# Attention B: other row tiles are turned in blocks by the vector engine

### What is the reference?

```python
q = (x @ Wq + bq).reshape(B, T, H, HD).transpose(0, 2, 1, 3)
k = (x @ Wk + bk).reshape(B, T, H, HD).transpose(0, 2, 1, 3)
v = (x @ Wv + bv).reshape(B, T, H, HD).transpose(0, 2, 1, 3)
...
score = jnp.einsum('bhqd,bhkd->bhqk', q, k) / jnp.sqrt(jnp.float32(HD))
attn = jax.nn.softmax(score, axis=-1)
out = jnp.einsum('bhqk,bhkd->bhqd', attn, v)
out = out.transpose(0, 2, 1, 3).reshape(B, T, E)
return out @ Wo + bo
```

### What was edited?

The steps whose tile is turned in blocks are given as a list. A count of blocks replaces the divisions by four in the waits, and the order of the DMA queue's work (copies of parts of q, moves of blocks, loads and stores of whole batches) follows the list. The number of block tiles a batch stays eight.

```diff
-        EVERY = 4
+        BLOCKS = (8, 11, 14, 17, 20, 22, 25, 28)
 
         def by_pe(g):
 
-            return g % EVERY != 0
+            return g not in BLOCKS
+
+        def blocks_to(i, g):
+
+            return len(BLOCKS) * i + sum(b < g for b in BLOCKS)
...
             def move_blocks(i, g):
 
                 u, _, _, hh, t = step_of(g)
-                sp.wait_ge(blocks_turned, G // EVERY * i + g // EVERY + 1)
+                sp.wait_ge(blocks_turned, blocks_to(i, g) + 1)
...
-                n = g // EVERY
+                n = blocks_to(0, g)
                 sp.dma_start(blocks_out[n, :, :], blocks_t[:, :]).then_inc(blocks_stored, 16)
-                sp.wait_ge(blocks_stored, 16 * (G // EVERY * i + n + 1))
+                sp.wait_ge(blocks_stored, 16 * (blocks_to(i, g) + 1))
...
-                copy_part(i, 0, 0)
-                move_blocks(i, 0)
-                copy_part(i, 1, 0)
-                move_blocks(i, 4)
-                copy_part(i, 0, 1)
-                copy_part(i, 1, 1)
-                move_blocks(i, 8)
+                for c in range(HALVES):
+                    for pair in range(2):
+                        copy_part(i, pair, c)
+                move_blocks(i, BLOCKS[0])
...
-                move_blocks(i, 12)
-                move_blocks(i, 16)
+                for g in BLOCKS[1:4]:
+                    move_blocks(i, g)
                 if before:
                     sp.wait_ge(f.xn_stored, 16 * i)
                     sp.sem_inc(f.xn2_free, 1)
-                for g in range(20, G, EVERY):
+                for g in BLOCKS[4:]:
                     move_blocks(i, g)
...
-                    pe.wait_ge(blocks_moved, 16 * NB * (G // EVERY * i + STEPS_U // EVERY * (u + 1)))
+                    if u > 0:
+                        pe.wait_ge(blocks_moved, 16 * NB * blocks_to(i, STEPS_U * (u + 1)))
...
-                if not (isinstance(i, int) and G * i + g == 0):
-                    dve.wait_ge(blocks_stored, 16 * (G // EVERY * i + g // EVERY))
+                if not (isinstance(i, int) and i == 0 and g == BLOCKS[0]):
+                    dve.wait_ge(blocks_stored, 16 * blocks_to(i, g))
```

More of the change, by code:

```diff
@@ L1860, in exps @@
                 elif g >= 2:
-                    act.wait_ge(blocks_turned, G // EVERY * i + (g - 2) // EVERY + 1)
+                    act.wait_ge(blocks_turned, blocks_to(i, g - 2) + 1)
                 act.activation(prob[:, g % 2, :], ring_s.view(key), ACT.Exp, bias=shift[:, g:g + 1],
@@ L2319, in two_layers @@
                                    scores, batch_start, from_pool["f1"], const_loaded, 80, entry)
-            attention_b(nc, entry, nc.dram_tensor("prob_blocks", [T * H // 4, P, S], F32).ap(), ident, gate,
+            attention_b(nc, entry, nc.dram_tensor("prob_blocks", [T, P, S], F32).ap(), ident, gate,
                         last_scatter, from_pool["f1"][1])
```

### What does the profiler show before the change?

One profiled execution on the slowest core, in us unless ns is written; L12 is line 12 of the kernel. 1 busy time (PEld: TensorE's weight loads), 2 busy tenths in 40 slices (PEclk: granted clock), 3 DMA queues, 4 the chain that ended last, 5 costly groups with the idle time before them and its releaser, 6 DMA issues. The chain is left out here.

```text
span 3321.3 us, 52699 instructions
## 1 busy us (share of the span) xinstructions
PE 3097.1 (93%) x17808; PEld 2475.7 (75%) x17808; DVE 2110.5 (64%) x3650; ACT 1376.8 (41%) x2540; POOL 1126.8 (34%) x1050
## 2 busy tenths in 40 slices
PE   7999989999999998899898898988979999999997
PEld 6778768888888887555555555555558888888886
DVE  5776657745555555878768787687747745555553
ACT  2434333334344333536445364464623334434432
POOL 1212110015777776220302303123010015767765
PEclk9999989999999999999999999999979999999999
DMA  2211132233454453314324243241332234454453
GB/s 64 76 63 38 51 115 84 87 114 88 96 114 99 96 119 74 105 59 132 88 89 126 63 133 92 79 138 58 121 114 94 84 108 90 96 118 96 96 117 45
DMA packets 246935, 309.00 MB, mean 93 GB/s; under 512 B 21056, under 2 KB 204864, under 8 KB 246848
## 3 DMA queue, kind: packets, MB, share of 16 engines
q1 hardware_dynamic: 197696, 240.72, 22.9%
q0 software_dynamic: 49152, 67.14, 11.8%
HBM read 173.57 MB, written 117.44 MB: 88 GB/s over the span
## 5 line engine op out<-in xcount | busy, mean ns | idle before, releaser
L1161 ACT ACTIVATE f_act_out<-f_bank_g 128x512 f32<-128x512 f32 x384 | 229.4, 597 | 905.6 <-PE f_bank_g L94 905.5
L1316 DVE TENSOR_TENSOR f_h<-f_bank_u,f_act_out 128x512 f32<-128x512 f32 x384 | 265.3, 691 | 381.1 <-ACT f_act_out L1161 176.4
L94 PE MATMUL f_bank_o<-f_w_high,f_h_high 128*128 128x256 f32 x1536 | 433.0, 282 | 5.9 <-DVE f_h_low L1321 5.9
L94 PE MATMUL f_bank_o<-f_w_low,f_h_high 128*128 128x256 f32 x1536 | 432.1, 281 | 0.0
L94 PE MATMUL f_bank_o<-f_w_high,f_h_low 128*128 128x256 f32 x1536 | 432.1, 281 | 0.0
L94 PE MATMUL f_bank_g<-f_xt_high,f_w_high 128*128 128x512 f32 x768 | 312.1, 406 | 14.2 <-DVE f_w_low L1012 10.9
L2145 DVE TENSOR_REDUCE b_row_shift<-b_bank_s 128x1 f32<-128x1024 f32 x256 | 310.5, 1213 | 22.9 <-PE b_bank_s L1981 21.5
L1862 ACT ACTIVATE b_prob<-b_bank_s,b_row_shift 128x1024 f32<-128x1024 f32 x256 | 284.5, 1111 | 74.5 <-DVE b_row_shift L2145 74.3
L94 PE MATMUL f_bank_g<-f_xt_high,f_w_low 128*128 128x512 f32 x768 | 301.0, 392 | 0.0
L94 PE MATMUL f_bank_g<-f_xt_low,f_w_high 128*128 128x512 f32 x768 | 300.5, 391 | 0.0
L1110 POOL DMA_INDIRECT f_tok<-xn,f_take_from x256 | 261.3, 1021 | 115.3 <-issue 59.8
(11 more groups left out here) (242 smaller groups left out, 6703.5 us busy)
## 6 DMA issues: line engine op xcount, KB each, us to landing
prob_blocks<-b_blocks_t SPq DMA_DIRECT2D x64, 512.0 KB, 2.6
f_tok<-xn SPq DMA_DIRECT2D x32, 512.0 KB, 4.5
f_raw<-in_L_ffn_Wg SPq DMA_DIRECT2D x32, 512.0 KB, 4.3
f_raw<-in_L_ffn_Wu SPq DMA_DIRECT2D x32, 512.0 KB, 5.5
f_raw<-in_L_ffn_Wd SPq DMA_DIRECT2D x32, 512.0 KB, 7.6
b_prob_t<-prob_blocks SPq DMA_DIRECT2D x128, 128.0 KB, 2.9
a_x<-in_x SPq DMA_DIRECT2D x8, 1024.0 KB, 5.6
x<-a_x SPq DMA_DIRECT2D x8, 1024.0 KB, 4.5
```

The source lines that it names most:

```text
L94: ins = pe.matmul(out, a(k), b(k), start=(first and n == 0), stop=(last and n == total - 1))
L1161: act.activation(act_out[:, f % 2, :], g_bank[f % 2][:, :], ACT.Gelu).then_inc(gelu_done[f % 2], 1)
L1316: dve.tensor_tensor(h[:, f % 2, :], u_bank[f % 2][:, :], act_out[:, f % 2, :], ALU.mult)\
```

### How long did it take before?

| | |
|---|---|
| time, median of 3 runs | 3324.55 us (3324.27 to 3325.03) |
| the profiled execution's own time | 3323.26 us |
| its span | 3321.3 us |
| TensorE (PE) busy | 3097.1 us, 93% |
| vector engine (DVE) busy | 2110.5 us, 64% |
| ScalarE (ACT) busy | 1376.8 us, 41% |
| block transpose, L2162, 64 of them | median 1234 ns, first at 1357.0 us, last at 2398.7 us |
| store of a block tile, 512 KB, issue to landing | median 2.6 us |
| one of its four reads, 128 KB, issue to landing | median 2.9 us |

### What was predicted before the run?

In attention B the vector engine was taken as the limit in a batch's first ten steps, TensorE from step 10. -0.8 - 1.6 + 1.1 = -1.3 us a batch, eight batches, about -10.5 us: 3314 us, 8 in 10 between 3304 and 3325.

### Faster or slower?

Slower: a run takes 1.0% more time than it did.

| | before | after |
|---|---|---|
| time, median | 3324.79 us (3324.27 to 3325.36, 4 runs) | 3360.87 us (3354.17 to 3361.65, 4 runs) |
| ratio, 95% interval | | 1.0104 (1.0087 to 1.0122) |
| span of the profiled execution | 3321.3 us | 3352.2 us |
| mean granted clock of TensorE | 0.984 | 0.979 |
| row maximum of step 0 to that of step 31, batch 3 | 93.66 us | 97.17 us |

The kernel took 36 us more after the change; 3314 us was forecast, with 3304 to 3325 as the range. Batches are counted from 0 to 7. The profiled execution after the change was the fastest of the four (3354.2 us); the other three, at about 3361 us, had a mean granted clock of 0.977, so the trace shows 31 of the 36 us.

What follows compares the result with a forecast made beforehand.

Steps and rivals of the forecast that it cites:

- The deadline: Step 18, sums of unit 1: the last block's way takes 10.7 us against TensorE's 9.6, so some 1.1 us waiting a batch.
- then 0.2 us, the store 2.7 us: Last block of unit 1: after 3.6 us to be done, 0.2 us, store 2.7, three issues 1.3, landing 2.9.
- the way to the other side: Units 1 and 2: whole-batch transfers slow the store to 5 us, both deadlines missed by 3 us, about 3334 us; slower 0.10.
- The gain of 0.8 us a batch: First ten steps: blocks 0 and 4 each swap a 1.23 us vector-engine transpose for a 0.69 us copy; 0.8 us after coupling.
- The term for TensorE: Steps 9 to 29: eight instead of six steps without TensorE's transposes, 0.79 us each, 1.6 us a batch gained.
- just about fits: Unit 2, block 22, sums at step 26: longer steps between, so its deadline is just about met.

### Why was the prediction wrong?

**The main cause.** A step begins one tile of 128 query rows, and eight tiles form a unit. The units are counted from 0, and the sums of unit 1 start at step 18, once all its tiles are turned. They now wait for tile 14, which is turned in blocks three steps before them and has to go to DRAM and back. With block 14 alone taken out of the changed kernel it took 3321.4 us instead of 3360.9, and step 18 fell from 7.0 to 2.3 us. The 4.7 us are a wait of 3.6 us and 1.1 us for matmuls at the lower clock after it (a sum took 1.11 us instead of 0.64). Over the eight batches step 18 is 32 us longer with block 14 than without; the spans before and after the change differ by 31 us.

**The deadline was seen, its size was wrong.** The prediction counted 10.7 us from the start of step 15's scores to the last byte of tile 14, against 9.6 us until the sums, and so 1.1 us of waiting a batch. That is what the kernel does where tile 14's own store is undisturbed: in batches 0 and 7, where that store took 2.7 us, the waits at step 18 were 1.6 and 1.25 us, and with the whole-batch load and store issued ahead of block 8 it was 1.24 us in the middle batches too. The failed step is "then 0.2 us, the store 2.7 us": it took the time of an undisturbed store, put what stands ahead of tile 14 in the buffer and in the queue at nothing, and looked only at tile 14's own way. In batch 3 the same way took 13.4 us (1818.71 to 1832.13). The transpose waited 0.9 us for the one buffer of turned blocks, the store was issued 0.8 us after the transpose instead of 0.2, behind tile 11's four reads, and it took 3.5 us instead of 2.7. With the load and the store moved ahead these three were 0, 0.2 and 2.7 us and the way took 10.9 us. What held the buffer and the queue was tile 11: its store goes out right behind the load of x and the store of xn, and its read-back was issued 8.1 us after it instead of 2.7. Before the change the slow store was that of tile 12 (5.2 us), and the sums came five steps after it was turned.

The prediction named this as the way to the other side (both deadlines missed by 3 us, because the whole-batch transfers slow the store to 5 us) and held it unlikely, though the trace before already showed the slow store behind the same two transfers. Its price of 3334 us doesn't follow from its own terms: -0.8 - 1.6 + 3 + 3 is 3.6 us a batch, 29 us in all, which gives 3353 us. One deadline missed by 3 us in all eight batches gives 3329 us. The way to the other side was priced too low as well.

The Trainium skill (DMA: Bandwidth & Descriptors, section Queues, rings and completion order) says that each DMA engine consumes the descriptors of one ring in order. The trace fits that: a store issued 1.6 us after a 1 MB store had its read-back issued after 8.1 us, an undisturbed one after 2.7 us. No run here separates the order in the queue from a bandwidth that the transfers share.

**The clock was left out.** After a wait of 3.6 us the granted clock averaged 0.65 to 0.76 over step 18, between its levels of 1.2 and 2.4 GHz; in two of the middle batches the next step was slow as well (0.83 and 0.79), and these batches were 1.6 to 2.0 us longer up to step 31. After waits of 1.25 and 1.6 us in batches 7 and 0 it stayed at 1.00. With tile 13 turned in blocks instead of tile 14 the delay was split into a wait at step 16 and one at step 18, and the kernel took 1.0065 times the time of the one before the change instead of 1.0104 times. In three of the six middle batches (2.5 to 2.7 us and then 1.0 to 1.1 us) the clock stayed at 1.00 and the sum took its normal 0.64 us; in the other three the wait at step 16 (2.5 to 3.3 us) was followed by 0.57 to 0.67 over 4 us. The Trainium skill (TensorE: Matmul & The Clock Gate, section HAM oscillation) describes this pattern, a DMA wait after which the next work starts at the lower clock; the trace agrees, with 1.11 us for a 0.64 us matmul.

**The gain of 0.8 us a batch (two x 0.54 us, less some coupling) for taking blocks 0 and 4 away was not there.** Doing that part alone gave 3322.8 us against 3323.5, and from the first row maximum of a middle batch to the eleventh 27.6 us both ways (in batch 0 it was 30.9 us instead of 29.8). The vector engine does save 0.5 us, and then waits 0.45 us for ScalarE's half of a q or k part. A nearly full vector engine was read as the only limit, while ScalarE's chain ended 0.05 us behind it.

**The term for TensorE was right where nothing covered it.** A step without TensorE's transposes was to save 0.79 us. Without block 14 most middle batches took 92.8 us from step 0 to 31, and with block 22 taken away as well 93.6 us. In the time of the whole kernel this doesn't show (3321.4 and 3321.6 us).

**That unit 2 "just about fits" holds for six of eight batches.** The last block of unit 2 is block 22, and its sums start at step 26. In batches 0 and 7 TensorE waited 2.7 and 1.6 us there. With block 22 taken away too, those waits are gone. The undisturbed store was the wrong term here as well: the stores of blocks 20 and 22 took 3.4 and 3.9 us in batch 0 and 4.1 and 3.7 us in batch 7, and 2.7 us each in a middle batch. Why they are longer in these two batches isn't shown. Batch 0 is also quicker from step 23 to 26 (8.4 us instead of 9.7), so its deadline comes earlier. In batch 0 the lower clock followed (0.60 over the next 4 us). Batch 0 took 97.2 us instead of 92.1 up to step 31, with the middle batches' transfers absent.

**The sum.** From the first row maximum to step 31 the eight batches took 777.8 us instead of 748.0, and the stretches between them 306.0 instead of 302.7: 33.1 us. Behind attention B 2.7 us are given back and ahead of it 0.5 us are lost, which leaves the 30.9 us between the spans.

**Still open.** In the 43 us between two batches the granted clock is sometimes 0.96 instead of 1.00, which costs 1.6 us each: in 2 of 7 such stretches before, 4 after the change, 5 without block 14, 1 without blocks 14 and 22. The low clock lies in the first 4 to 5 us after one wait of TensorE at step 34, where the vector engine has to empty the bank of the sums. In the kernel before it was 0.57 from 1728.33 to 1732.33, and 1.00 at the same place of the next batch (1866.32 to 1870.32). That wait is equally long with the low clock and without it (2.4 us, after batch 0 2.1 us), so its length alone doesn't decide. The stretch after batch 0 had the low clock in all five kernels in which that batch waited for block 22, and in none of the other three; with one trace of each kernel that is a hint and no proof. What decides was not tried. It is also why the three slower runs after the change, at a clock of 0.977, can't be broken down further.

### What carries over to other kernels?

A tile that goes through DRAM and back has a deadline, and its chain begins at the oldest transfer ahead of it in the queue and at the buffer that it shares, not at its own turn. Add up the chain with what is really in the queue in that part of the loop, and look for the slowest store of its kind in the trace, not the median. Before work is moved off an engine that looks full, see which engine's result it will wait for next: a gain ends where the second chain stands.

### What had not been expected of the hardware

A wait of 3.6 us cost TensorE 4.7 us up to the end of the step, and 0.3 us more in the next one. In the eight traces, inside attention B, none of 103 waits of TensorE from 1.0 to 1.85 us was followed by a lower granted clock (the mean of the 5 us after it), 50 of 129 from 1.9 to 3.0 us were, and so were all seven from 3.3 to 3.6 us. So the same delay in two pieces was cheaper only in batches where the clock then held. A 512 KB store that lands in 2.7 us by itself held its buffer for 5.2 to 8.1 us when it was issued 1.6 to 5.4 us behind a 1 MB load and a 1 MB store of the same queue, and 3.5 us when it came right behind the four reads of the block before.
